# Layer one of a recommendation tower gives its output transposed: W1 stationary, the features moving, in blocks of 128

## What was changed

Layer one now holds a block of 128 columns of W1 stationary and moves the features (the dense ones or a chunk of Z), 128 samples; the four blocks of a tile give h transposed, 128 hidden units by 128 samples each, and the ReLU writes them straight to h1T. The steps "hidden" are gone from all three lists. The bias of layer two is held as a high and a low f32r row (partitions 0 and 32 of 33, zeros between) and added by one f32r product with ones, where it was an fp32 product with one row. Eight steps "fill" on TensorE each multiply ones by ones four times into a bank of PSUM that isn't read before it is written anew. "late" is split in two steps, the last tile's layer two goes to another bank of PSUM, and the three lists have a new order.

```diff
+FILL = 4
-PIECES = [(t, 0, H1) for t in range(LAST)] + [(LAST, 0, H1 // 2), (LAST, H1 // 2, H1)]
+BLOCKS = H1 // P
+PIECES = [(t, 0, BLOCKS) for t in range(LAST)] + [(LAST, 0, BLOCKS // 2), (LAST, BLOCKS // 2, BLOCKS)]
+LO_ROW = 32
 PE_ORDER = """
-rows2.5 hidden0 gram2.0 two0 gram2.1 rows3.0 bias1 gram2.2 gram2.3 one1 hidden1 rows3.1 one2 two1 rows3.2 hidden2 rows3.3
-rows3.4 bias2 gram3.0 gram3.1 gram3.2 gram3.3 rows3.5 two2 late0 early3 bias3 early4 one3 one4 hidden3 hidden4 two3 two4
+fill1 fill5 onehot0 dense0 rows0.0 onehot1 fill7 fill3 onehot2 onehot3 rows0.1 rows0.2 rows0.3 onehot4 rows0.4
+onehot5 rows1.0 rows0.5 onehot6 rows1.1 onehot7 rows1.2 rows1.3 gram0.0 gram0.1 fill6 rows1.4 rows2.0 gram0.2
+gram0.3 rows1.5 gram1.0 rows2.1 rows2.2 fill4 gram1.1 gram1.2 gram1.3 fill2 fill0 rows2.3 rows2.4 one0 bias0
+rows2.5 gram2.0 rows3.0 two0 gram2.1 gram2.2 gram2.3 rows3.1 one1 rows3.2 bias1 two1 rows3.3 one2 bias2 rows3.4
+gram3.0 gram3.1 gram3.2 gram3.3 rows3.5 two2 late0 late1 early3 early4 one3 bias3 one4 two3 two4
 """
...
-        h1 = sb("h1", [P, 2, H1])
-        h1T = sb("h1T", [P, H1 // P, P])
+        h1T = sb("h1T", [P, 2, BLOCKS, P])
+        b2_hl = sb("b2_hl", [LO_ROW + 1, H2], f32r)
+        ones_hl = sb("ones_hl", [LO_ROW + 1, P], f32r)
-        ps2 = psum[:, 7, 0:H2]
+        ps2 = [psum[:, 7, 0:H2]] * LAST + [psum[:, 6, 0:H2]]
...
-                    nc.scalar.activation(h1[:, t % 2, first:end], ps1[piece], ACT.Relu).then_inc(h1_ready, 1)
+                    nc.scalar.activation(h1T[:, t % 2, first:end, :], ps1[piece], ACT.Relu).then_inc(h1_ready, 1)
...
+                if step == "fill":
+                    for _ in range(FILL):
+                        nc.tensor.matmul(psum[:, 6, 0:P], ones[:, :], ones[:, :], start=True, stop=True)
...
-                    if t < LAST or step == "early":
-                        product(ps1[piece], [x[:, t, :, :].rearrange("d i q -> d (i q)") for x in denseT], [w[:, cols] for w in w1s], True, False)
                     pe.wait_ge(Zlo_ready, t + 1 + int(t == LAST and step == "one"))
-                    for c in chunks:
-                        last = product(ps1[piece], [x[:, t % 2, c, :] for x in Zp],
-                                       [w[:, c, cols] for w in w1p], False, step == "one" and c == chunks[-1])
+                    for block in range(first, end):
+                        cols = slice(P * block, P * (block + 1))
+                        dst = ps1[piece][:, block - first, :]
+                        if t < LAST or step == "early":
+                            product(dst, [w[:, cols] for w in w1s],
+                                    [x[:, t, :, :].rearrange("d i q -> d (i q)") for x in denseT], True, False)
+                        for c in chunks:
+                            last = product(dst, [w[:, c, cols] for w in w1p], [x[:, t % 2, c, :] for x in Zp],
+                                           False, step == "one" and c == chunks[-1])
...
-                    nc.tensor.matmul(ps2, ones[0:1, :], b2s[:, :], start=True, stop=False)
+                    nc.tensor.matmul(ps2[t], ones_hl[:, :], b2_hl[:, :], start=True, stop=False)
...
-                    for c in range(first // P, end // P):
-                        last = nc.tensor.matmul(ps2, h1T[:, c, :], w2s[:, c, :], start=False,
-                                                stop=c == H1 // P - 1)
+                    for block in range(first, end):
+                        last = nc.tensor.matmul(ps2[t], h1T[:, t % 2, block, :], w2s[:, block, :], start=False,
+                                                stop=block == BLOCKS - 1)
```

More of the change, by code:

```diff
@@ L72 @@
 PAIR_COPIES = 8
-PIECES = [(t, 0, H1) for t in range(LAST)] + [(LAST, 0, H1 // 2), (LAST, H1 // 2, H1)]
+BLOCKS = H1 // P
+PIECES = [(t, 0, BLOCKS) for t in range(LAST)] + [(LAST, 0, BLOCKS // 2), (LAST, BLOCKS // 2, BLOCKS)]
+LO_ROW = 32
 BY_DVE = [len(PIECES) - 1]
 PE_ORDER = """
-onehot0 dense0 onehot1 onehot2 rows0.0 onehot3 rows0.1 rows0.2 rows0.3 rows0.4 rows1.0 onehot4 rows0.5 onehot5
-rows1.1 rows1.2 rows1.3 onehot6 onehot7 gram0.0 rows1.4 gram0.1 gram0.2 rows2.0 rows1.5 gram0.3 gram1.0 rows2.1
@@ L82 @@
-gram1.1 gram1.2 gram1.3 rows2.2 one0 rows2.3 bias0 rows2.4 rows2.5 hidden0 gram2.0 two0 gram2.1 rows3.0 bias1
-gram2.2 gram2.3 one1 hidden1 rows3.1 one2 two1 rows3.2 hidden2 rows3.3 rows3.4 bias2 gram3.0 gram3.1 gram3.2
-gram3.3 rows3.5 two2 late0 early3 bias3 early4 one3 one4 hidden3 hidden4 two3 two4
+fill1 fill5 onehot0 dense0 rows0.0 onehot1 fill7 fill3 onehot2 onehot3 rows0.1 rows0.2 rows0.3 onehot4 rows0.4
+onehot5 rows1.0 rows0.5 onehot6 rows1.1 onehot7 rows1.2 rows1.3 gram0.0 gram0.1 fill6 rows1.4 rows2.0 gram0.2
@@ L85 @@
+gram0.3 rows1.5 gram1.0 rows2.1 rows2.2 fill4 gram1.1 gram1.2 gram1.3 fill2 fill0 rows2.3 rows2.4 one0 bias0
+rows2.5 gram2.0 rows3.0 two0 gram2.1 gram2.2 gram2.3 rows3.1 one1 rows3.2 bias1 two1 rows3.3 one2 bias2 rows3.4
+gram3.0 gram3.1 gram3.2 gram3.3 rows3.5 two2 late0 late1 early3 early4 one3 bias3 one4 two3 two4
 """
 ACT_ORDER = """
-hi0 make0 hi1 onehot0 make1 dense0 hi2 hi3 make2 onehot1 rows0.0 make3 hi4 onehot2 rows0.1 rows0.2 rows0.3 hi5
-rows0.4 make4 make5 rows0.5 hi6 rows1.0 make6 rows1.1 hi7 onehot3 onehot4 make7 onehot5 rows1.2 onehot6 rows1.3
@@ L89 @@
-weights0 weights1 onehot7 weights2 rows1.4 rows1.5 rows2.0 pairs0.0 weights3 rows2.1 pairs1.0 rows2.2 rows2.3
-relu0 rows2.4 rows2.5 hidden0 rows3.0 pairs2.0 relu1 hidden1 rows3.1 relu2 rows3.2 hidden2 rows3.3 rows3.4
-rows3.5 pairs3.0 pairs3.1 relu3 hidden3
+hi0 hi1 make0 make1 dense0 make2 hi2 rows0.0 hi3 make3 onehot0 hi4 onehot1 onehot2 rows0.1 hi5 make4 rows0.2 hi6
+make5 rows0.3 rows0.4 make6 onehot3 rows0.5 hi7 onehot4 rows1.0 onehot5 make7 onehot6 rows1.1 onehot7 rows1.2
+rows1.3 weights0 weights1 rows1.4 rows1.5 rows2.0 weights2 weights3 pairs0.0 rows2.1 rows2.2 pairs1.0 weights4
@@ L92 @@
+rows2.3 rows2.4 rows2.5 relu0 pairs2.0 rows3.0 relu1 rows3.1 rows3.2 rows3.3 relu2 rows3.4 rows3.5 pairs3.0
+pairs3.1 relu3
 """
 DVE_ORDER = """
-make0.0 make0.1 lo0 make1.0 lo1 make1.1 make2.0 make2.1 lo2 lo3 make3.0 make3.1 dense0 make4.0 lo4 make4.1 lo5
-make5.0 make5.1 make6.0 lo6 make6.1 make7.0 make7.1 lo7 weights0 weights1 pairs0.0 parts0.0 weights2 weights3
-pairs1.0 parts1.0 two0 pairs2.0 parts2.0 two1 pairs3.0 two2 parts3.0 pairs3.1 parts3.1 relu4 hidden4 two3
+make0.0 make0.1 lo0 make1.0 lo1 make1.1 make2.0 dense0 lo2 make2.1 make3.0 lo3 make3.1 make4.0 lo4 make4.1
@@ L97 @@
+make5.0 lo5 make5.1 make6.0 lo6 make6.1 make7.0 lo7 make7.1 weights0 pairs0.0 weights1 weights2 weights3
+parts0.0 weights4 pairs1.0 parts1.0 pairs2.0 two0 parts2.0 two1 pairs3.0 parts3.0 pairs3.1 parts3.1 relu4 two2
+two3
 """
@@ L169, in tower @@
         ones = sb("ones", [P, P])
-        h1 = sb("h1", [P, 2, H1])
-        h1T = sb("h1T", [P, H1 // P, P])
-        b2s = sb("b2s", [1, H2])
+        h1T = sb("h1T", [P, 2, BLOCKS, P])
+        b2_hl = sb("b2_hl", [LO_ROW + 1, H2], f32r)
+        ones_hl = sb("ones_hl", [LO_ROW + 1, P], f32r)
         w3s = sb("w3s", [P, H2])
@@ L175, in tower @@
         y = sb("y", [P, TILES])
+        b2s = h2w[0:LO_ROW + 1, :]
         psum = ctx.enter_context(nc.psum_tensor("psum", [P, 8, 512], fp32))
         gram, featT = psum[:, 0:4, :], psum[:, 4:6, :]
-        ps1 = [psum[:, 6, :]] * LAST
-        ps1 += [gram[:, half, 0:H1 // 2] for half in range(2)]
-        ps2 = psum[:, 7, 0:H2]
+        ps1 = [psum[:, 6, :].rearrange("h (b n) -> h b n", n=P)] * LAST
+        ps1 += [gram[:, first:end, 0:P] for t, first, end in PIECES if t == LAST]
+        ps2 = [psum[:, 7, 0:H2]] * LAST + [psum[:, 6, 0:H2]]
         row_id_psum = psum[:, 7, H2:H2 + 2 * max_rows].rearrange("p (w r) -> p w r", w=2)
@@ L223, in tower @@
         h1_ready_dve = sem("h1_ready_dve")
-        featT_dve = sem("featT_dve")
         ps2_ready = sem("ps2_ready")
+        b2_zeroed = sem("b2_zeroed")
         h2_ready = sem("h2_ready")
@@ L229, in tower @@
         stored = sem("stored")
-        banks = [s for s in steps_of(PE_ORDER) if s[0] in ("dense", "rows", "late", "hidden")]
-        copied = [s for s in steps_of(ACT_ORDER) if s[0] in ("dense", "onehot", "rows", "hidden")]
+        banks = [s for s in steps_of(PE_ORDER) if s[0] in ("dense", "rows") or s == ("late", 0)]
+        copied = [s for s in steps_of(ACT_ORDER) if s[0] in ("dense", "onehot", "rows")]
         blocks = [(i, c) for i in range(N_ONEHOT) for c in range(rows_per_part[i])]
@@ L288, in grams_done @@
         def grams_done(t, x):
-            return 4 * (t + 1) + x
+            return 4 * (t + 1) + 2 * x
         def late_gram():
@@ L321, in tower @@
                     for c in range(CHUNKS)]
+        weights += [((w2_loaded, 16 * 4), b2_hl[:, :], b2_hl[LO_ROW:LO_ROW + 1, :], b2s[:, :])]
         program = ctx.enter_context(nc.Block())
@@ L360, in _ @@
             sp.dma_start(w2s[:, :, :], w2.rearrange("(c p) n -> p c n", p=P)).then_inc(w2_loaded, 16)
```

(68 more changed lines are left out.)

## The program it belongs to

```python
e = stack([tbl_f[ids[:, f]] for f in range(26)], axis=1)      # 512 x 26 x 128
combined = concatenate([dense[:, None, :], e], axis=1)        # 512 x 27 x 128
inter = einsum('bfd,bgd->bfg', combined, combined)            # 27 x 27 per sample
z = concatenate([dense, inter[:, triu_i, triu_j], dense], axis=1)   # 512 x 607
h = maximum(z @ W_top1 + b_top1, 0)                           # 512 x 512
h = maximum(h @ W_top2 + b_top2, 0)                           # 512 x 256
y = h @ W_top3                                                # 512 x 1
```

## Baseline

| | |
|---|---|
| time, median of 3 runs | 127.1 us (125.51 to 127.39) |
| the profiled execution | 125.89 us, span 124.1 us, mean granted clock of TensorE 0.917 |
| TensorE busy (matmuls) | 105.1 us, 85% |
| VectorE, ScalarE busy | 75.8 us, 65.8 us |
| GpSimd busy | 70.2 us, of which the 72 gathers 70.0 us |

### Profiler output for the unedited kernel

How to read it: one execution, slowest core, us unless ns; L and a number is a source line. 1 busy time by engine, 2 the same in 40 slices (tenths; PEclk the granted TensorE clock), 3 DMA queues, 4 the chain that set the end, 5 groups by cost and what they waited for, 6 DMA issues and landing times. The chain is left out here.

```text
span 124.1 us, 3364 instructions
## 1 busy us (share of the span) xinstructions
PE 105.1 (85%) x1384; PEld 85.0 (68%) x1384; DVE 75.8 (61%) x110; ACT 65.8 (53%) x143; POOL 70.2 (57%) x76
## 2 busy tenths in 40 slices
PE   6909996979559999969799849999969989999991
PEld 6807773657347887637598838687947859897960
DVE  6097799999982989997003979602294110967022
ACT  4035279969897399995316809531283260824020
POOL 1878778787887777878777787878783000000000
PEclk9985599999976999999999985999999999995599
DMA  1899989389896999412112121212121000000000
GB/s 48 207 235 264 260 203 261 92 234 274 217 246 118 251 359 335 137 45 65 46 48 69 48 63 48 62 49 63 48 63 42 5 0 5 0 5 0 0 0 1
DMA packets 6656, 14.01 MB, mean 113 GB/s; under 512 B 2185, under 2 KB 2954, under 8 KB 6642
## 3 DMA queue, kind: packets, MB, share of 16 engines
q1 hardware_dynamic: 4338, 9.08, 27.0%
q0 software_dynamic: 2304, 4.72, 14.9%
HBM read 13.79 MB, written 0.00 MB: 111 GB/s over the span
## 5 line engine op out<-in xcount | busy, mean ns | idle before, releaser
L377 POOL DMA_INDIRECT rows<-tbl,index x72 | 70.0, 972 | 24.1 <-issue 21.3
L491 DVE TENSOR_TENSOR onehot_dve<-onehot_ids,psum 125x2048 fp32r<-125x2048 int32 (+1 forms) x16 | 34.0, 2150 | 8.3 <-PE psum L624 5.0
L624 PE MATMUL psum<-onehot_dve,table_hi 125*128 125x512 f32 x60 | 23.0, 451 | 5.5 <-ACT table_hi L385 4.8
L521 DVE COPY Z<-psum 32x224 f32<-32x224 f32 (+5 forms) x40 | 13.8, 345 | 20.2 <-PE psum L668 12.3
L624 PE MATMUL psum<-onehot_dve,table_lo 125*128 125x512 f32 x60 | 22.1, 438 | 1.5 <-DVE table_lo L463 1.5
L385 ACT ACTIVATE XT<-psum 128x384 f32<-128x384 f32 x34 | 16.9, 508 | 11.9 <-PE psum L642 6.9
L624 PEld LDWEIGHTS psum<-onehot_dve,table_hi 125*128 125x128 f32 x60 | 12.2, 215 | 9.6 <-ACT table_hi L385 5.4
L385 ACT ACTIVATE Z<-psum 32x224 f32<-32x224 f32 (+5 forms) x40 | 12.4, 309 | 9.6 <-PE psum L668 6.3
L668 PE MATMUL psum<-XT 128*32 128x28 f32 x768 | 14.3, 230 | 3.1 <-issue 2.2
L668 PEld LDWEIGHTS psum<-XT 128*32 128x32 f32 x768 | 13.3, 160 | 5.1 <-issue 3.4
L624 PEld LDWEIGHTS psum<-onehot_dve,table_lo 125*128 125x128 f32 x60 | 12.6, 214 | 5.4 <-DVE onehot_dve L491 1.8
(11 more groups left out here) (53 smaller groups left out, 111.0 us busy)
## 6 DMA issues: line engine op xcount, KB each, us to landing
tables_raw<-tbl SPq DMA_DIRECT2D x4, 560.0 KB
onehot_ids<-ids_by_table SPq DMA_DIRECT2D x8, 256.0 KB, 5.4
tables_raw<-tbl SPq DMA_DIRECT2D x4, 448.0 KB
rows<-tbl,index POOLq DMA_INDIRECT x72, 3.7
w_raw<-w_pairs SPq DMA_DIRECT2D x1, 768.0 KB, 9.7
w1d<-w_dense SPq DMA_DIRECT2D x1, 512.0 KB
w2s<-w SPq DMA_DIRECT2D x1, 512.0 KB
tables_raw<-tbl SPq DMA_DIRECT2D x4, 65.0 KB
```

Source lines behind the costliest of these rows:

```text
L377: pool.indirect_dma_start(rows[:, t % 2, k, :], None, tables[f], bass.IndirectOffsetOnAxis(ap=index[:, t, f:f + 1], axis=0),).then_inc(gat ...
L491: nc.vector.tensor_tensor(onehot_dve[0:PART, ring_at[n][0]:ring_at[n][1], :], onehot_ids[i % 3][0:PART, :].unsqueeze(1).to_broadcast(shape ...
L521: nc.vector.tensor_copy(*pair_block(t, x, i, j)).then_inc(pairs_dve, 1)
L624: mm = nc.tensor.matmul(bank, part[i % 2][0:PART, c, :], x[0:PART, :], start=(c == 0 and part is table_hi), stop=(c == r - 1 and part is t ...
```

## Expected

From about 94 us TensorE's summed work at its granted clock sets the end. With layer one unchanged, savings of 1.4, 0.9 and 1.1 us (3.4 us) plus 0.6 us led to likeliest 123.1 us, range 118.5 to 133.

## Measured

The edit cost 3.2% of the run time.

| | before | changed |
|---|---|---|
| time, median of 4 runs | 126.69 us (125.51 to 127.39) | 130.65 us (129.89 to 131.36) |
| ratio, 95% interval | 1 | 1.032 (1.021 to 1.043) |
| the profiled execution's span | 124.1 us | 128.1 us |
| mean granted clock of TensorE | 0.917 | 0.947 |
| TensorE busy: matmuls, weight loads | 105.1 us, 85.0 us | 116.3 us, 100.8 us |

The account below looks back on a forecast made before the run.

Parts of the forecast that it names:

- If a product's time follows its columns, layer one costs what it does now: Layer one, all tiles: same columns in twice as many products of 128 columns, so no added time.
- The other side: Layer one: 128-column product costs as much as 256; 11.5 us last tile, 5.8 tile 2, some 132 us; slower 0.34.
- About 1.4 us for the gap between layer one and layer two: Last tile: half of layer two fills the 1.44 us of ReLU, transposes and copies; about 1.4 us saved.
- 0.9 us for the bias: Before the last piece: two fp32 passes, 1.15 us, become one 256-column product of 0.12 to 0.24 us; 0.9 us saved.
- About 1.7 us for the transposes and the bias of tiles 0 to 2: Tile 2's transposes and bias save about 1.1 us; transposes of tiles 0 and 1 add 0.6 us.
- The lower clock there again: Last tile: 4.05 us of narrow products ahead of the last piece stay, so the lower clock is expected again.
- No gain from the idle products on the path: TensorE's path to the end: the added idle products were expected to bring no gain.

## Afterwards

### Why the prediction was wrong

Main cause: an f32r product with 128 stationary columns starts no sooner than 0.111 us after the one before at full clock, and 0.213 us at the lower one, the time that its weights take to load; at the lower clock that was so for 128 and for 64 moving columns. The change cut layer one into more products of fewer columns, and so about doubled it: from about 2.8 us (12 products of 512 columns, 0.23 us apart) to 5.31 us (48 of 128) in each of the first three tiles at full clock, and in the last tile, at the lower clock, from 5.09 us (21 of the 24 products of 256 columns; the last three run beside the ReLU) to 10.45 us (48 of 128). Three runs show that the stationary side sets the pace. With half of the stationary columns in the last tile the products started 0.060 us apart at full clock, in place of 0.111. With half of the moving columns there they stayed 0.213 us apart at the lower clock. With 256 columns moved by each load of the last tile, by half as many loads, they were 0.12 us apart at full clock, so that twice the columns cost next to nothing. With half as many loads for as many columns in all tiles the kernel took 117.55 us in place of 130.65, a part of it because the clock stayed low for a shorter time.

A page bears on it: the Trainium skill, "TensorE: Matmul & The Clock Gate", section "LDWEIGHTS (loading the stationary operand)", gives a load as the number of columns over 1.2 in ns, whatever the contraction. By that, 128 columns take an estimated 107 ns and 64 take 53; the trace agrees at full clock with starts 111 and 60 ns apart, and has 213 ns for 128 columns at the lower clock.

Point by point:

- "If a product's time follows its columns, layer one costs what it does now": the forecast went by this branch, and this is the step that failed. The rows read for it were all of 256 or 512 moving columns, 0.12 and 0.23 us apart at full clock, behind which a load of about 0.11 us hides; they couldn't show what a product costs whose own columns no longer cover its load. The products of the last tile took 10.45 us on the chain in place of 5.09.
- The other side was named, a product of 128 columns that costs as much as one of 256, and priced with 132 us. Its mechanism came true; that the 130.65 us lie so near is in part luck. It put 6.4 us on the last tile's products, where the chain has 5.36 more: it took 0.24 us each, the mean of the 21 on the chain, and they start 0.213 us apart. It left out tiles 0 and 1, the lower clock under layer two (1.26 us), and what the idle products save.
- The way in which that rival's cost reaches the end was only half right. It put 3 us on tile 2 alone. With half the loads in all tiles the last tile's gram, the small products ahead of its layer one, starts at 96.26 in place of 101.14, so the doubled products of the three earlier tiles cost 4.9 us. The idle products give as much back: with them left out this gram starts at 108.40. So both kernels reach it at nearly the same time, the changed one at 101.14 and the kernel before at 101.48, and the loss that is left stands in the last tile, 4.72 us there. What the new order of the lists did for it no run tells apart.
- About 1.4 us for the gap between layer one and layer two: the gap is gone, 0 in place of 1.44 us, as the first half of layer two runs while VectorE does the last ReLU. But only 0.16 us of it is left at the end of the span. The clock had come back when layer two began before, and its eight matmuls took 2.01 us; now it had not, and they took 3.27.
- 0.9 us for the bias: 1.15 became 0.51 us, 0.64 saved.
- About 1.7 us for the transposes and the bias of tiles 0 to 2: hidden in the same sum. All that the change saved and added up to the last tile came to 0.56 us, by which its layer one starts earlier.
- "The lower clock there again": right, but its length was taken from before. It lasted about 6 us then, and now some 13, to the end of layer two.
- "No gain from the idle products on the path": wrong by 7 us. Without them the changed kernel takes 137.75 us, since the clock then falls in tile 0's layer one (10.13 us in place of 5.31) and in other places.

The clock is the second factor. With idle products put beside the narrow late ones it stayed up through the last tile's layer one and layer two, and the kernel took 126.55 us in place of 130.65, still no faster than the kernel before (1.018 of it). So the loss hangs on both together: twice the loads, and the lower clock under them. What the clock answers to is not settled by these runs. Behind the same late products it fell in the changed kernel, with 64 moving columns and, for a shorter time, with half the loads in all tiles; it stayed up in the profiled executions with 64 stationary columns and with half the loads in the last tile alone.

The profile of the changed kernel shows the limit where the matmul row doesn't. In tile 2's layer one the matmul row is full in both kernels (2.99 of 3.05 us, then 5.31 of 5.31 us), while the row of weight loads rises from 70% (2.15 of 3.05 us) to 99% (5.24 of 5.31 us). The Trainium skill, "Perfetto Trace Analysis", section "Identifying the Most-Contended Engine", has TensorE judged by the share of its peak rate and by its weight loads' busy share, not by that of its matmuls; the trace agrees.

### What to carry to other kernels

Before swapping which operand is stationary, count weight loads as well as columns. With 128 f32r columns stationary, the starts at full clock were 0.111 us apart for 128 moving columns, 0.12 for 256 and 0.23 for 512: a product paid about the larger of its load and its moving columns, and rows of long products don't show the load. Here such blocks want 256 moving columns or more to cover it; two tiles moved together would do that, which wasn't built here as a complete kernel. And price the same work at both levels of the clock where the trace shows a dip: a change that makes a dip longer can lose behind it what it saved, as layer two did here (3.27 us in place of 2.01).

### What was not expected of the hardware

- An f32r product of 64 moving columns costs the same 0.213 us at the lower clock as one of 128 or 256; with 64 stationary and 128 moving columns it costs 0.060 us at full clock.
- Idle fp32 products, put where TensorE has gaps or narrow work, paid for themselves and more: with eight steps of them (8.2 us busy) the kernel was 7 us faster, and with two more (2.18 us) another 4.1 us, their own time counted.
- The time of one and the same kernel scatters, and mostly falls as the mean clock rises: the kernel before took between 121.7 us (mean clock 0.972) and 127.9 us (0.916).
